# A graph layer with routed experts on one core: ScalarE clears the sums and runs four chunks ahead, and the two kinds of owner products become one pass

## The chip, the cores and the metric

The kernel is written in Bass for one core of a Trainium2 chip. A core has five engines that work through their own instruction streams and meet through semaphores: TensorE (PE in the profile, with its weight loads as PEld), VectorE (DVE), ScalarE (ACT), GpSimd (POOL) and SyncE (SP), which here only issues DMAs. PE writes to PSUM; DVE and ACT take results from there. The metric is the device time in microseconds (us) of one launch; lower is better. Each kernel is timed in several runs, and one further execution is profiled.

## The reference, cut to what matters

```python
def reference(x, src, dst, ...):                 # x: 3125 x 256, 50000 edges sorted by dst
    # graph layer on n = layernorm(x)
    Q, K, V = n @ Wq + bq, n @ Wk + bk, n @ Wv + bv        # 8 heads of 32
    s = einsum('nhc,nhc->nh', Q, K) / sqrt(32)
    alpha = leaky_relu(s[src] + s[dst], 0.2)               # with a loop at every node
    a = softmax of alpha over the edges of one dst
    attn = segment_sum(V[src] * a, dst)
    h = batch_norm(n + attn @ Wo + bo)
    h = batch_norm(h + relu(h @ W1 + b1) @ W2 + b2)
    x = x + h
    # experts on f = layernorm(x): 6 experts, the best 2 of each node
    logits = softmax(relu(f @ router_w1 + router_b1) @ router_w2 + router_b2)
    top_w, top_i = top_k(logits, 2);  w = softmax(top_w)
    out_e = relu(relu(f @ w1_e + b1_e) @ w2_e + b2_e) @ w3_e + b3_e
    return x + sum over the two experts of w * out_e
```

All arrays are float32 apart from the indices.

## The kernel before

The program is a row of blocks, one behind the other; each opens with an instruction stream for every engine it needs, and all engines join at its end. The blocks are: the projection (`plan_and_project`), the edges (`run_steps`, the longest), the merge of the attention (`merge_attention`), the feed-forward part (`feed_forward`), the routing (`route_nodes`) and the experts (`run_experts`). The order on each engine is written out by hand; nothing plans it.

**The projection.** The 3125 nodes are 25 tiles (`NT`) of 128. Their rows come in four groups (`XGROUPS`: tiles 0 to 3, 4 to 11, 12 to 17, 18 to 24), each by one or two DMAs from SP. DVE clears some small buffers, converts indices that GpSimd made with iota (lines 344 to 353), and then takes each group's statistics (line 357), aggregates them (363) and adds epsilon (365). ACT issues eight small DMAs of edge borders (lines 269 and 272), then takes the square root of the group's variance (`std`, line 277), and DVE makes scale and offset of it (370 to 372). For each tile j, ACT normalizes (`normalize`, line 285), PE transposes (480), ACT evacuates the transpose (`evacuate`, 293), PE multiplies with the three weight matrices (`product`, 489), DVE adds the biases and reduces the scores (`heads`, 380 to 382), ACT keeps the scores (`keep_s`, 297), GpSimd keeps the transposed rows (256) and SP stores the row. ACT's loop over j has in it, in this order: evacuate j, the square root of the next group (at j = 0, 8 and 14), normalize j + 2, keep the scores of j - 2. PE transposes tile j + 1 ahead of the product of tile j. At j = 6, 12, 14, 16 and 18 PE has extra products that find each edge tile's place.

GpSimd also clears `home`, the sums of the edges block: 26 x 272 float32 on each partition, in one memset at line 251, which stands ahead of its copies of the tiles. `home` is first used in the next block.

**The routing.** The tiles are worked in seven chunks of four tiles (`CHUNKS`, `MC`; the last has one). ACT scales and shifts the transposed rows of a chunk (`shift_y`, line 1678, two instructions, into the half k = m % 2 of `y`), PE transposes them back (1771), DVE adds them to x (1880) and takes the statistics for the layer norm (1884 to 1889), ACT the square root (`ln_std`, 1685), DVE the reciprocal and the negated mean (1895, 1896), then DVE normalizes the first two tiles of the chunk (1902) and ACT the others (`scale_x2`, 1707). PE transposes the result (1781), ACT copies it (`copy_x2T`, 1692), PE multiplies with the router's first matrix (1789), ACT takes the ReLU (`router_relu`, 1698) and PE multiplies with the second (`logits`, 1796). PE's order for chunk m is: transposes of the normalized chunk m, transposes of y for chunk m + 3, logits of m - 1, router product of m. `shift_y` of chunk m waits until PE has transposed chunk m - 2, which had the same half of `y`. ACT's order for chunk m is:

```python
        for m, k, tiles in chunks:
            if m + 3 < CHUNKS:
                shift_y(*chunks[m + 3])
            copy_x2T(m, k, tiles)
            if m + 2 < CHUNKS:
                ln_std(*chunks[m + 2])
            if m + 1 < CHUNKS:
                scale_x2(*chunks[m + 1])
            router_relu(m, k, tiles)
```

After the last logits, DVE finds the best two experts of each node and its slot (lines 1913 to 1971), while PE and ACT compute all experts for tiles 22 and 23 (`ALLJ`), which are not routed. A slot number is split into a column (hi, 50 of them) and a lane (lo, 128). There are 2 x 25 = 50 pairs of choice and tile. For each pair DVE makes a one-hot row of hi (`hi1`, line 1974, all pairs at once), the same times the node's lane in its tile (`hiP`, 1977, the lane codes), and a one-hot row of lo (`lo1`, 1980, in five groups of ten pairs). ACT makes the hi rows times the pair's number (`second_hot`, 1741, one instruction a pair, 12 + 12 + 26 of them between its other work). PE then multiplies, with lo of a pair as the weights, first the 50 lane codes and then the 50 numbered rows (1849), each pass into its own 50 columns of one PSUM tile. DVE meanwhile does small operations (1983 to 2000), waits for the products, and copies them (2003) to make the lists by which the experts block gathers and scatters rows.

**The experts.** PE first finishes two experts for tiles 22 and 23 (line 1500: 16 products of the first layer, 16 of the second), then works through 28 tiles of routed rows.

Of the kernel before, what the change touches and what calls it, by code (L numbers as in the profile page):

```python
# [17 lines left out]
BF16 = mybir.dt.bfloat16  # L18
# [116 lines left out]
def plan_and_project(nc, a, io, keep, plan, nodes, home):  # L135
# [32 lines left out]
    opens = plan["opens"]  # L168
    iotaI = a.sb("iotaI", [P, P], I32)
# [11 lines left out]
    ident_ready = a.sem("ident_ready")  # L181
    var_ready = a.sem("var_ready")
# [57 lines left out]
    def _(pool):  # L240
        nc.gpsimd.iota(tileI[:], pattern=[[TC, TCH]], base=0, channel_multiplier=1).then_inc(iotas, 1)
# [9 lines left out]
        nc.gpsimd.memset(home[:], 0.0)  # L251
# [10 lines left out]
    def _(act):  # L262
# [32 lines left out]
        def keep_s(j):  # L295
            act.wait_ge(row_ready, j + 1)
            nc.scalar.copy(sTab[:, j, :], qkv[:, j % 2, 3 * D:]).then_inc(s_kept, 1)
# [4 lines left out]

        std(0)
        normalize(0)
        normalize(1)
        for j in range(NT):
            evacuate(j)
            if j == 0:
                std(1)
            if j == 8:  # L310
                std(2)
            if j == 14:
                std(3)
            if j + 2 < NT:
                normalize(j + 2)
            if j >= 2:
                keep_s(j - 2)
            if j == 13:
                act.wait_ge(picked, 2)
                nc.scalar.copy(dst[:], psPick[0][:, 0:STEPS]).then_inc(dst_kept, 1)  # L320
            if 17 <= j < 20:
                keep_pick(("prev", "first", "final")[j - 17], HEADS, (j - 17) * 32)
            if j == 20:
                keep_pick("isLast", P, 0, 3)
# [1196 lines left out]
def route_nodes(nc, a, io, keep, wts, routed):  # L1521
# [48 lines left out]
    hi1 = a.sb("hi_hot", [P, 2, 2 * NT, SLOTC], BF16)  # L1570
    hiP = a.sb("hi_lane", [P, 2 * NT, SLOTC], BF16)
# [69 lines left out]
    HOTG = 10  # L1641
# [27 lines left out]
    def _(act):  # L1669
# [46 lines left out]
        scale_x2(*chunks[0])  # L1716
        for m, k, tiles in chunks:
            if m + 3 < CHUNKS:
                shift_y(*chunks[m + 3])
            copy_x2T(m, k, tiles)  # L1720
            if m + 2 < CHUNKS:
                ln_std(*chunks[m + 2])
            if m + 1 < CHUNKS:
                scale_x2(*chunks[m + 1])
            router_relu(m, k, tiles)
# [12 lines left out]
        def second_hot(lo, hi):  # L1738
            act.wait_ge(hi_ready, 1)
            for i in range(lo, hi):  # L1740
                nc.scalar.activation(hi1[:, 1, i, :], hi1[:, 0, i, :], ACT.Copy, scale=float(i + 1)).then_inc(hiA_ready, 1)
# [19 lines left out]
        second_hot(24, 2 * NT)  # L1761

    @block.tensor
    def _(pe):
# [78 lines left out]
        for n in range(2):  # L1843
            for i in range(2 * NT):
                if n == 0:
                    pe.wait_ge(lo_ready, i // HOTG + 1)
                else:
                    pe.wait_ge(hiA_ready, i + 1)
                last = nc.tensor.matmul(psOwner[:, n * SLOTC:(n + 1) * SLOTC], lo1[:, i, :], hiP[:, i, :] if n == 0 else hi1[:, 1, i, :],
                                        start=(i == 0), stop=(i == 2 * NT - 1))  # L1850
# [3 lines left out]
    def _(dve):  # L1854
# [119 lines left out]
        c.link(nc.vector.tensor_tensor(hi1[:, 0, :, :], bcast(iota16[:, 0:SLOTC].unsqueeze(1), [P, 2 * NT, SLOTC]),  # L1974
                                       bcast(hi16[:].unsqueeze(2), [P, 2 * NT, SLOTC]), ALU.is_equal))
        apart(dve, hi_ready)
        nc.vector.tensor_scalar(hiP[:], hi1[:, 0, :, :], lane[:, 0:1], None, ALU.mult).then_inc(hiP_ready, 1)
        for g in range(0, 2 * NT, HOTG):
            t = slice(g, g + HOTG)
            nc.vector.tensor_tensor(lo1[:, t, :], bcast(iota16[:].unsqueeze(1), [P, HOTG, P]),  # L1980
                                    bcast(lo16[:, t].unsqueeze(2), [P, HOTG, P]), ALU.is_equal).then_inc(lo_ready, 1)
# [362 lines left out]
```

## Time and profile before

| | us |
|---|---|
| median of 3 runs | 1062.4 |
| their range | 1061.2 to 1063.79 |
| the profiled execution | 1063.11 |
| its span, first to last instruction | 1061.4 |

| engine | busy us | share of the span |
|---|---|---|
| PE | 825.7 | 78% |
| PEld | 537.1 | 51% |
| DVE | 697.4 | 66% |
| ACT | 512.8 | 48% |
| POOL | 533.2 | 50% |

The projection takes the first 103 us of the span, the routing the stretch from 793 to 870 us, the experts the rest from there. The shares of busy time are means over blocks with different limits, so the stretches are read one by one. Most of POOL's time is the gathering of rows by indirect DMAs in the edges block. In the timeline a row stands for one instruction or for several alike that follow each other (their count behind the x); the bracket at its end tells how long the engine had idled and what ended that. SPq and ACTq are the issues of DMAs by these engines.

### The profile page before, as it was taken

What the parts mean: (1) busy time and instruction counts of PE and PEld (TensorE: products, weight loads), DVE (VectorE), ACT (ScalarE), POOL (GpSimd) and SP (SyncE); (2) the same over time, 40 slices, a digit from 0 to 9 for tenths busy, and PEclk for the clock granted to TensorE, in tenths of its full rate; (3) what the DMA queues carried; (4) which work ended last, traced back from release to release, by engine and by line L of the source; (5) the groups of instructions that cost most, each with busy time, mean ns of one, the idle gap of its engine ahead of it and who ended that gap; (6) DMA issues with size and microseconds to landing.
All of it is one profiled execution on the core that took longest, in us unless ns stands there. A gap on an engine that the chain in (4) does not pass through costs nothing. (4 is left out here: it accounts for less than half of the span.)

```text
span 1061.4 us, 17121 instructions
## 1 busy us (share of the span) xinstructions
PE 825.7 (78%) x3738; PEld 537.1 (51%) x3738; DVE 697.4 (66%) x1829; ACT 512.8 (48%) x1288; POOL 533.2 (50%) x566
## 2 busy tenths in 40 slices
PE   4997458568878887787887774889986989999960
PEld 2554235335545544444544442434445668888850
DVE  7865458658989888788788887862237571532227
ACT  2332766456776765666665640222216544444430
POOL 3101777777777777777777731400000014777740
PEclk9999558878898889989788988889997999999995
DMA  6101774444444444444444420054001102322229
GB/s 191 47 31 62 213 147 111 112 114 111 115 111 110 116 110 113 118 111 116 112 111 111 108 67 0 1 189 140 0 0 60 65 11 63 97 92 93 85 62 340
DMA packets 64379, 105.23 MB, mean 99 GB/s; under 512 B 17855, under 2 KB 46042, under 8 KB 64282
## 3 DMA queue, kind: packets, MB, share of 16 engines
q0 software_dynamic: 24480, 68.56, 23.8%
q1 hardware_dynamic: 38934, 35.60, 10.5%
q8 instruction: 33, 0.54, 0.2%
q14 instruction: 64, 0.52, 0.2%
q10 hardware_dynamic: 868, 0.00, 0.1%
HBM read 86.90 MB, written 16.41 MB: 97 GB/s over the span
## 5 line engine op out<-in xcount | busy, mean ns | idle before, releaser
L670 POOL DMA_INDIRECT steps_rows<-node_table,plan_step_srcI x410 | 392.2, 957 | 133.8 <-issue 115.2
L1126 PE MATMUL steps_psHome<-steps_rows,steps_hotHome 128*128 128x272 f32 x832 | 308.1, 485 | 61.9 <-DVE edges_home L878 36.3
L878 DVE TENSOR_TENSOR edges_home<-edges_home,steps_psHome 128x272 f32 x416 | 179.9, 432 | 86.7 <-PE steps_psHome L1126 57.7
L1126 PEld LDWEIGHTS steps_psHome<-steps_rows,steps_hotHome 128*128 128x128 f32 x832 | 154.4, 219 | 144.6 <-DVE edges_home L878 86.4
L735 ACT ACTIVATE steps_away<-plan_iota,plan_negRel 128x128 bf16<-128x128 f32 x416 | 132.0, 389 | 0.0
L957 DVE TENSOR_TENSOR steps_rows<-steps_rows,steps_psExp 128x1024 f32<-128x1024 f32 x104 | 126.3, 1214 | 0.3 <-ACT steps_psExp L764 0.3
L2097 POOL DMA_INDIRECT experts_xg<-x_rows,dense_gatherI x50 | 56.3, 1126 | 94.5 <-POOLq L2315 76.9
L772 ACT CAST steps_hotHome<-steps_hot 128x512 f32<-128x512 bf16 x104 | 64.2, 617 | 62.8 <-PE steps_psHome L1126 62.8
L758 ACT COPY steps_hotT<-steps_psHot 128x512 bf16<-128x512 bf16 x104 | 55.8, 587 | 32.4 <-PE steps_psHot L1083 32.4
L489 PE MATMUL project_psQKV<-nodes_wqkv,project_xnT_ring 128*128 128x512 f32 (+1 forms) x200 | 70.5, 497 | 0.1
L2103 POOL DMA_INDIRECT expert_rows<-experts_zo,dense_scatterI x50 | 50.0, 1000 | 36.4 <-DVE experts_zo L2172 29.6
L738 ACT ACTIVATE steps_hot<-steps_away 128x512 bf16<-128x512 bf16 x104 | 65.5, 629 | 3.3
L2172 DVE TENSOR_TENSOR experts_zo<-experts_psE,dense_eb 128x256 f32<-128x256 f32 x50 | 21.2, 424 | 56.8 <-PE experts_psE L2241 56.8
L2164 DVE COPY experts_wbuf<-dense_ew 128x1028 f32 x28 | 20.0, 716 | 53.0 <-ACT experts_h L2135 52.2
L2135 ACT ACTIVATE experts_h<-experts_psB,experts_wbuf 128x256 f32<-128x256 f32 (+1 forms) x56 | 25.2, 450 | 59.9 <-PE experts_psB L2228 59.8
L1426 ACT ACTIVATE ffn_hidden<-ffn_psF,all_b 128x512 f32<-128x512 f32 (+1 forms) x28 | 17.7, 633 | 70.8 <-PE ffn_psF L1438 70.4
L1474 DVE SCALAR_TENSOR_TENSOR all_xnT<-ffn_psY,all_b,all_xnT 128x512 f32 (+2 forms) x14 | 9.5, 682 | 62.7 <-PE ffn_psY L1449 62.7
L489 PEld LDWEIGHTS project_psQKV<-nodes_wqkv,project_xnT_ring 128*128 128x128 f32 x200 | 36.9, 194 | 27.0 <-issue 25.5
L1438 PE MATMUL ffn_psF<-all_xnT,all_w 128*128 (+2 forms) x112 | 46.1, 566 | 4.8 <-DVE all_xnT L1466 4.8
L1076 PE MATMUL steps_psJoin<-all_ident,steps_ss 128*128 128x128 f32 x26 | 8.9, 344 | 52.4 <-ACT steps_ss L748 51.2
L2241 PE MATMUL experts_psE<-dense_ew,experts_h 128*128 x200 | 48.5, 383 | 0.9 <-ACT experts_h L2135 0.5
L1092 PEld LDWEIGHTS steps_psD<-steps_s_parts,steps_hotT 128*128 128x128 bf16 x416 | 33.7, 104 | 29.8 <-issue 18.5
(352 smaller groups left out, 1375.3 us busy)
## 6 DMA issues: line engine op xcount, KB each, us to landing
edges_x_rows<-node_table SPq DMA_DIRECT2D x768, 1.0 KB
steps_rows<-node_table,plan_step_srcI POOLq DMA_INDIRECT x410
experts_z<-expert_rows SPq DMA_DIRECT2D x10, 512.0 KB, 7.5
node_table<-project_qkv SPq DMA_DIRECT2D x25, 132.0 KB, 1.8
dense_xN<-in_x_dram SPq DMA_DIRECT2D x1, 3072.0 KB
dense_ew<-in_L_ffn_expert_w_dram SPq DMA_DIRECT2D x4, 768.0 KB
x_rows<-route_x SPq DMA_DIRECT2D x6, 512.0 KB, 2.9
out_dram<-dense_xN SPq DMA_DIRECT2D x6, 512.0 KB
```

The source lines that it names most:

```text
L489: last = nc.tensor.matmul(psQKV[j % 2][:, lo:hi], xnT_ring[:, j % 2, c * P:(c + 1) * P], wqkv[:, c, lo:hi], start=(c == 0), stop=(c == DC ...
L670: pool.indirect_dma_start(rows[b % RING][:, s, 0:ROW], None, io["table"], bass.IndirectOffsetOnAxis(plan["srcI"][:, b * SB + s:b * SB + s ...
L735: last = nc.scalar.activation(away[:, g % 2, s, :], plan["iota"][:], ACT.Abs, bias=plan["negRel"][:, bass.ds(x * SB + g * G + s, 1)])
L738: nc.scalar.activation(hot16[:, k, g, :, :], away[:, g % 2, :, :], ACT.Relu, bias=1.0, scale=-1.0).then_inc(hot_ready, 1)
L758: nc.scalar.copy(hotT[:, g % 2, :, :], psHot[g % 2][:]).then_inc(hotT_ready, 1)
L772: nc.scalar.copy(hotHome[:, g % 2, :, :], hot16[:, k, g, :, :]).then_inc(home_hot_ready, 1)
L878: nc.vector.tensor_tensor(h, h, psHome[(k * SB + s) % BANKS][:, 0:HOME], ALU.add).then_inc(home_added, 1)
L957: nc.vector.tensor_tensor(v, v, ex, ALU.mult).then_inc(msg_ready, 1)
L1126: nc.tensor.matmul(psHome[(k * SB + s) % BANKS][:, 0:HOME], hotHome[:, s // G % 2, s % G, :], rows[k][:, s, :], start=True, stop=True).the ...
L2097: pool.indirect_dma_start(xg[:, i % GRING, b, :], None, io["x2"], bass.IndirectOffsetOnAxis(gatherI[:, col:col + 1], 0)).then_inc(gathered ...
L2103: pool.indirect_dma_start(io["mixed"], bass.IndirectOffsetOnAxis(scatterI[:, col:col + 1], 0), zo[:, i % 2, b, :], None).then_inc(zo_out[i ...
L2241: last = nc.tensor.matmul(psE[col % 2][:, 0:D], h2[:, i % 2, c, b * P:(b + 1) * P], ew3[:, bass.ds(e, 1), c, :].rearrange("p a n -> p (a n ...
```

## The change

The edit has three parts. In the projection, GpSimd's memset of `home` goes; GpSimd clears a single column `zero` as its first instruction, and ACT copies that column over `home` in four pieces of 128 x 1768, behind the kept scores at j = 4, 6, 9 and 11. In the routing, `shift_y` of chunk 3 stands ahead of ACT's loop, and in the loop the chunk four ahead is shifted between `scale_x2` and `router_relu`, where before the chunk three ahead was shifted at the head of the loop. For the owner products, the lane codes and the numbered rows of a pair now lie side by side in `hiP`, so one product of 100 columns takes the place of two of 50; the four pairs of tiles 22 and 23 are left out of the products, of ACT's rows and of the lo rows; the lo rows come in groups of 11, 11, 11, 12 and 1 pairs.

```diff
@@ plan_and_project
+    zero = a.sb("zero", [P, 1])
+    zero_ready = a.sem("zero_ready")
...
     def _(pool):
+        nc.gpsimd.memset(zero[:], 0.0).then_inc(zero_ready, 1)
         nc.gpsimd.iota(tileI[:], pattern=[[TC, TCH]], base=0, channel_multiplier=1).then_inc(iotas, 1)
...
-        nc.gpsimd.memset(home[:], 0.0)
...
+        flat = home[:].rearrange("p a d -> p (a d)")
+        CLEAR = (NT + 1) * HOME // 4
+
+        def clear(n):
+            nc.scalar.copy(flat[:, n * CLEAR:n * CLEAR + CLEAR], bcast(zero[:, 0:1], [P, CLEAR]))
+
+        act.wait_ge(zero_ready, 1)
         std(0)
         normalize(0)
         normalize(1)
...
                 normalize(j + 2)
             if j >= 2:
                 keep_s(j - 2)
+            if j in (4, 6, 9, 11):
+                clear((4, 6, 9, 11).index(j))
@@ route_nodes
-    hi1 = a.sb("hi_hot", [P, 2, 2 * NT, SLOTC], BF16)
-    hiP = a.sb("hi_lane", [P, 2 * NT, SLOTC], BF16)
+    hi1 = a.sb("hi_hot", [P, 2 * NT, SLOTC], BF16)
+    hiP = a.sb("hi_codes", [P, 2 * NT, 2, SLOTC], BF16)
...
-    HOTG = 10
+    ROUTED = [k * NT + j for k in range(2) for j in range(NT) if j not in ALLJ]
+    HOTG = ((0, ALLJ.start // 2), (ALLJ.start // 2, ALLJ.start), (ALLJ.stop, ALLJ.stop + 11), (ALLJ.stop + 11, NT + ALLJ.start), (NT + ALLJ.stop, 2 * NT))
...
         scale_x2(*chunks[0])
+        shift_y(*chunks[3])
         for m, k, tiles in chunks:
-            if m + 3 < CHUNKS:
-                shift_y(*chunks[m + 3])
             copy_x2T(m, k, tiles)
             if m + 2 < CHUNKS:
                 ln_std(*chunks[m + 2])
             if m + 1 < CHUNKS:
                 scale_x2(*chunks[m + 1])
+            if m + 4 < CHUNKS:
+                shift_y(*chunks[m + 4])
             router_relu(m, k, tiles)
...
-            for i in range(lo, hi):
-                nc.scalar.activation(hi1[:, 1, i, :], hi1[:, 0, i, :], ACT.Copy, scale=float(i + 1)).then_inc(hiA_ready, 1)
+            for i in ROUTED[lo:hi]:
+                nc.scalar.activation(hiP[:, i, 1, :], hi1[:, i, :], ACT.Copy, scale=float(i + 1)).then_inc(hiA_ready, 1)
...
-        second_hot(24, 2 * NT)
+        second_hot(24, len(ROUTED))
...
-        for n in range(2):
-            for i in range(2 * NT):
-                if n == 0:
-                    pe.wait_ge(lo_ready, i // HOTG + 1)
-                else:
-                    pe.wait_ge(hiA_ready, i + 1)
-                last = nc.tensor.matmul(psOwner[:, n * SLOTC:(n + 1) * SLOTC], lo1[:, i, :], hiP[:, i, :] if n == 0 else hi1[:, 1, i, :],
-                                        start=(i == 0), stop=(i == 2 * NT - 1))
+        for n, i in enumerate(ROUTED):
+            pe.wait_ge(hiA_ready, n + 1)
+            pe.wait_ge(lo_ready, [lo <= i < hi for lo, hi in HOTG].index(True) + 1)
+            last = nc.tensor.matmul(psOwner[:, 0:2 * SLOTC], lo1[:, i, :], hiP[:, i, :, :].rearrange("p a s -> p (a s)"),
+                                    start=(n == 0), stop=(n == len(ROUTED) - 1))
...
-        nc.vector.tensor_scalar(hiP[:], hi1[:, 0, :, :], lane[:, 0:1], None, ALU.mult).then_inc(hiP_ready, 1)
-        for g in range(0, 2 * NT, HOTG):
-            t = slice(g, g + HOTG)
-            nc.vector.tensor_tensor(lo1[:, t, :], bcast(iota16[:].unsqueeze(1), [P, HOTG, P]),
-                                    bcast(lo16[:, t].unsqueeze(2), [P, HOTG, P]), ALU.is_equal).then_inc(lo_ready, 1)
+        nc.vector.tensor_scalar(hiP[:, :, 0, :], hi1[:], lane[:, 0:1], None, ALU.mult).then_inc(hiP_ready, 1)
+        for lo, hi in HOTG:
+            t = slice(lo, hi)
+            nc.vector.tensor_tensor(lo1[:, t, :], bcast(iota16[:].unsqueeze(1), [P, hi - lo, P]),
+                                    bcast(lo16[:, t].unsqueeze(2), [P, hi - lo, P]), ALU.is_equal).then_inc(lo_ready, 1)
```

## Rows read from the trace of the kernel before

**Rows 1.** Chain that ended last, first pieces: start us, us, what.

```profile
870.72 5.38 PE experts_psA L1500 x16
876.09 3.45 PE experts_psB L1500 x16
```

**Rows 2.** Timeline, projection's front: start us, us, engine, line, operation, out<-in.

```profile
2.62 5.99 POOL L251 MEMSET edges_home<- 128x7072 f32 x1
3.10 5.55 DVE L344 TENSOR_SCALAR project_stepOfI<-project_stepOfI 128x16 int32<-128x16 int32 x1
4.33 4.01 ACTq L272 DMA_DIRECT2D project_nextI<-in_dst_dram  x4
8.38 1.28 ACT L277 ACT_TABLE_LOAD   x1 [8.38 <-issue]
9.62 1.40 DVE L357 BATCH_NORM_STATS2 project_x_stats<-edges_x_rows 128x6 f32<-128x256 f32 x4
11.66 0.21 ACT L277 ACTIVATE project_x_std<-project_x_var 128x4 f32<-128x4 f32 x1 [2.01 <-DVE project_x_var L365]
12.71 2.71 DVE L357 BATCH_NORM_STATS2 project_x_stats<-edges_x_rows 128x6 f32<-128x256 f32 x8 [0.23 <-DMA edges_x_rows<-in_x_dram]
16.34 0.21 ACT L277 ACTIVATE project_x_std<-project_x_var 128x8 f32<-128x8 f32 x1 [2.01 <-DVE project_x_var L365]
```

**Rows 3.** DMA issues, 0 to 60 us: count, KB each, us to landing.

```profile
edges_x_rows<-in_x_dram SPq DMA_DIRECT2D x1, 512.0 KB, 3.9
```

**Rows 4.** Timeline, the products of tiles 0 and 1.

```profile
14.47 4.72 PE L489 MATMUL project_psQKV<-nodes_wqkv,project_xnT_ring 128*128 128x512 f32 x8
19.25 2.75 PE L489 MATMUL project_psQKV<-nodes_wqkv,project_xnT_ring 128*128 128x512 f32 x8
```

**Rows 5.** One line's instructions, line 708: count, ns min/median/max, forms.

```profile
L708 ACT COPY edges_x_rows<-plan_dst_of_step x7: 402/617/621, 103.1 to 114.2; 128x512 f32<-128x512 f32 x6, 128x256 f32<-128x256 f32 x1
```

**Rows 6.** Timeline, projection, around tiles 4 and 9.

```profile
26.83 0.20 ACT L297 COPY all_sTab<-project_qkv 128x8 f32<-128x8 f32 x1 [0.91 <-DVE project_qkv L382]
30.45 2.75 PE L489 MATMUL project_psQKV<-nodes_wqkv,project_xnT_ring 128*128 128x512 f32 x8
43.62 0.36 ACT L293 COPY project_xnT_ring<-project_psT 128x256 f32<-128x256 f32 x1
46.08 2.75 PE L489 MATMUL project_psQKV<-nodes_wqkv,project_xnT_ring 128*128 128x512 f32 x8
```

**Rows 7.** Waits, 812 to 840 us: who <- for whom: us in total, times, longest.

```profile
PE route_psY L1771 <- ACT route_y L1678: 3.3, 3, 1.3
```

**Rows 8.** Windows, one round: length, busy us of PE, PEld, DVE, ACT, POOL; clock, DMA.

```profile
818.70:824.60 5.90, 4.59 (x30) 3.35 (x29) 4.41 (x18) 4.14 (x9) 0.00 (x0) 1.00 0.26 89
```

**Rows 9.** Timeline, routing, chunks 4 and 5.

```profile
821.43 1.28 DVE L1880 TENSOR_TENSOR dense_xN<-dense_xN,route_psY 128x512 f32<-128x512 f32 x2 [1.01 <-PE route_psY L1771]
825.40 0.73 DVE L1902 TENSOR_SCALAR route_x<-dense_xN,route_ln_mv,route_ln_rstd 128x256 f32<-128x256 f32 x2 [0.23 <-DVE route_ln_negmean L1896]
828.43 1.04 PE L1781 MATMUL route_psX<-all_ident,route_x 128*128 128x128 f32 x8
```

**Rows 10.** Timeline, routing's end, and first line 851 in the edges block.

```profile
107.67 0.43 DVE L851 TENSOR_SCALAR plan_edge<-edges_x_rows 128x508 bf16<-128x508 f32 x1
...
854.64 2.76 DVE L1974 TENSOR_TENSOR route_hi_hot<-route_iota,route_hi 128x2500 bf16<-128x2500 bf16 x1 [0.15 <-DVE route_hi L1971]
857.55 0.87 DVE L1977 TENSOR_SCALAR route_hi_lane<-route_hi_hot,route_lane 128x2500 bf16<-128x2500 bf16 x1
858.34 7.09 DVE L1980 TENSOR_TENSOR route_lo_hot<-route_iota,route_lo 128x1280 bf16<-128x1280 bf16 x5
864.53 3.59 ACT L1741 ACTIVATE route_hi_hot<-route_hi_hot 128x50 bf16<-128x50 bf16 x26
865.75 2.62 PE L1849 MATMUL route_psY<-route_hi_hot,route_lo_hot 128*128 128x50 bf16 x50
868.10 0.17 DVE L2000 TENSOR_TENSOR dense_expert_share<-route_share 128x12 f32<-128x12 f32 x1
```

More of the change, by code:

```diff
@@ L1973, in _ @@
         apart(dve, slot_ready)
-        c.link(nc.vector.tensor_tensor(hi1[:, 0, :, :], bcast(iota16[:, 0:SLOTC].unsqueeze(1), [P, 2 * NT, SLOTC]),
+        c.link(nc.vector.tensor_tensor(hi1[:], bcast(iota16[:, 0:SLOTC].unsqueeze(1), [P, 2 * NT, SLOTC]),
                                        bcast(hi16[:].unsqueeze(2), [P, 2 * NT, SLOTC]), ALU.is_equal))
         apart(dve, hi_ready)
-        nc.vector.tensor_scalar(hiP[:], hi1[:, 0, :, :], lane[:, 0:1], None, ALU.mult).then_inc(hiP_ready, 1)
-        for g in range(0, 2 * NT, HOTG):
-            t = slice(g, g + HOTG)
-            nc.vector.tensor_tensor(lo1[:, t, :], bcast(iota16[:].unsqueeze(1), [P, HOTG, P]),
-                                    bcast(lo16[:, t].unsqueeze(2), [P, HOTG, P]), ALU.is_equal).then_inc(lo_ready, 1)
+        nc.vector.tensor_scalar(hiP[:, :, 0, :], hi1[:], lane[:, 0:1], None, ALU.mult).then_inc(hiP_ready, 1)
[3 more added lines that the diff above has]
+                                    bcast(lo16[:, t].unsqueeze(2), [P, hi - lo, P]), ALU.is_equal).then_inc(lo_ready, 1)
         late = slice(EFULL, ETILES)
```

## The prediction, made before the changed kernel ran

> **What bounds the kernel now.** I read the chain that ended last first. It begins at 870.67, where the last of the program's blocks (the experts) starts, and never leaves that block; its first pieces are [rows 1]. Every block ends in a barrier that all engines join, so each block has its own chain, and what one block gains passes to the end in full unless a later block loses it again. The change touches two blocks: the projection (0 to 103 us) and the routing (793 to 870 us). For these I read the timeline stretch by stretch, then the waits.
>
> The projection's front is bound by DVE and ACT. GpSimd's memset of the sums runs from 2.62 to 8.61, and DVE's conversion at line 344, of 16 columns only, from 3.10 to 8.65: it ends when the memset ends [rows 2]. Everything behind it on DVE is late by that, down to the first statistics at 9.62. ACT had its table at 8.38 + 1.28 = 9.66 and got its first square root at 11.66. From tile 1 on PE goes from product to product; one takes 2.75 us, and a little for the transposes [rows 4, 6].
>
> In the routing's first part PE waits three times, 3.3 us in sum, for ACT's shifted rows y [rows 7]: ACT computes y of chunk m + 4 only behind the router's ReLU of chunk m, PE transposes it ahead of the next router product, and that product releases the next ReLU. In one whole round of 5.9 us PE has 4.59 us of work, DVE 4.41, ACT 4.14 [rows 8]: none is full, the round is a ring of waits.
>
> The routing's end is shared by DVE and ACT. DVE makes the one-hot rows (2.76 us), the lane codes (0.87), five groups of lo rows (7.09), then small operations until 868.27. The owner products end at 868.37, paced by ACT, which makes the last 26 of its 50 rows between 864.53 and 868.12, 0.138 us each [rows 10].
>
> **The change, part by part.**
>
> *The memset leaves GpSimd.* Without it DVE's 5.55 us become about the 0.15 of such a small operation, so DVE reaches the first statistics at 9.62 - 5.4 = 4.2. Their data then decide: the program's first DMA, 3.9 us to landing [rows 3], so about 5. From the statistics to the square root it took 11.66 - 9.62 = 2.04, so the root could start at 7. ACT is not ready before 9.66: its own DMA issues hold it till 8.34, then comes the table load [rows 2]. Both lie beside the memset and touch none of its data, so the root comes at 9.66, 2.0 us earlier. Next is late: the second group of rows. DVE waited for its DMA until 12.71, and ACT's second root at 16.34 follows from that alone; it stands in ACT's queue ahead of tile 2's normalization, done some 0.7 us behind it. Tile 0's product, 14.47 to 19.19 at well over half as long again as the next (4.72 against 2.75 us for as many products, so most of it at the 1.2 GHz level) [rows 4], moves to 12.47 to 17.19. PE transposes tile 2 ahead of tile 1's product, which so starts at about 17.45 instead of 19.25: 1.8 us. The tiles behind keep their distances. Bounds: 2.0 by ACT; 1.35 if the clock still rises when it did, towards 18.4, with 0.9 us of tile 1 at half pace; zero, should another wait hold the front.
>
> *ACT clears, four copies of 128x1768.* No row has that width. The copy at line 708, which also reads one column repeatedly, took 0.617 for 128x512 and 0.402 for 128x256 [rows 5], 0.84 ns a column: 0.617 + 1256 x 0.84 ns = 1.67 us each, 6.7 in all. What covers it: at tile 4 ACT is through with its scores at 27.03, and the evacuation behind the clear (0.36) must be done at 30.45, when its product starts: room for 3.06 us. Tiles 6 and 11 have the same pattern. At tile 9, where ACT is catching up, the evacuation started at 43.62 and the clear pushes in ahead of it: room for 46.08 - 0.36 - 43.62 = 2.1 us [rows 6]. All four fit: I take 0. Bounds: nothing gained beyond the memset's removal, and 1 us lost for each us by which a clear outgrows its room. The new wait, on a tiny memset that is GpSimd's first instruction, is over before ACT has issued its DMAs; ACT's first square root is queued behind it.
>
> *The routing order.* y of chunk m + 4 is now computed ahead of the ReLU of chunk m, in the time in which ACT waited for the router. Its own wait (transposes of chunk m + 2) is met a round before. So PE's three waits go: -3.3. What is late next is DVE: its add of chunk 5 waited 1.01 us for those transposes, and DVE can't come forward by more than that. So its half of chunk 4's normalized rows comes at 825.40 - 1.01 = 824.39 and takes 0.73, and PE, 0.2 behind, transposes them at 825.35 instead of 828.43 [rows 9]. Gain 3.1 us; from there to the end of the logits the order is unchanged. The cost: on ACT the ReLU stands behind y. ACT's 4.14 us of a round leave it 0.4 to spare within PE's 4.59, so over a round it isn't late; at the loop's start it may be. Bounds: 2.0, if one wait (1.3, the longest) stays in another form, and 3.3.
>
> *The owner products.* DVE: 46 x 128 columns in five groups instead of 50 x 128. A group of 1280 costs 7.09 / 5 = 1.42, nearly all of it per column, so four rows fewer save 512 / 1280 x 1.33 = 0.53. The lane codes are written with gaps now (50 of every 100 columns). Bounds: 0.87 as before, 2.76 at the pace of the one-hot rows with as many columns. The scaled copy with gaps at line 851 did 508 columns in 0.43, faster than that pace (2.76 / 2500 x 508 = 0.56) [rows 10]; I take 0.87. ACT: 46 rows, of which the last stretch has 22 instead of 26: 4 x 0.138 = 0.55 earlier, 867.57. PE: 0.052 a product now (2.62 / 50), and at twice the columns at most double that, below ACT's 0.138; so the last product still follows ACT, 0.25 behind: 867.82. DVE's small operations end at 868.27 - 0.53 = 867.74. Both move alike: 0.55 us. Bounds: -1.35 with the slow lane codes, 0.65.
>
> By the Trainium skill (VectorE: DVE Perf Modes, What auto-detection actually checks) a single-source operation keeps its fastest mode if all tensors are 16-bit with step one and the outermost counts are even. 50 rows of 50 meet that, so by it the gaps cost nothing; by the one-hot rows' pace the sum would be 1.9 us smaller.
>
> **Sum.** 1.8 + 3.1 + 0.55 = 5.45 us. The profiled execution took 1063.1 (its span of 1061.4 and 1.7 around it), so it would be 1057.7. The median of the runs is 1062.4, 0.7 below it: 1057.0.
>
> **Rivals.**
>
> 1. *The gapped lane codes run at one column a cycle.* +1.89 on DVE, which then leads to the end: 5.45 - 1.89 = 3.56, 1058.9. For it: no row has this shape and type. Against it: line 851.
>
> 2. *The tensor clock at the experts' start.* There the first 16 products take 5.38 us and the next 16, of the same size, 3.45 [rows 1]: PE starts at the lower level, behind 2.3 us of idling, and gets the higher one later. Now PE does 46 products instead of 100 ahead of that, and waits for ACT between most of the last 22. If the second 16 run at the lower level too, it costs 5.38 - 3.45 = 1.9: 1058.9. If already the first 16 run at the higher, the block gains as much: 1055.1. Against both: the stretch of idling is unchanged. The Trainium skill says (TensorE: Matmul & The Clock Gate, Part 1: The HAM clock gate) that the lower level is the default and activity lifts it; by that rule the thinner pass speaks against the change.
>
> 3. *The memset was not what held the front*, or the first rows land later: only the routing gains, 3.65: 1058.8. For it: no row shows the conversion without the memset beside it. Against it: 8.61 and 8.65 end together.
>
> 4. *Slower: the clears outgrow their room.* ACT works in order, so a clear of T us holds the evacuation behind it, and PE's next product with that. The rooms sum to 3 x 3.06 + 2.1 = 11.28; the loss is 4T - 11.28 and outweighs the gain from T = 4.2 on, 2.5 times my estimate. If one clear took what GpSimd needed for all of it (5.99), the loss would be 12.7 and the time 1062.4 + 12.7 - 5.45 = 1069.6. For it: no row of that width. Against it: line 708's two widths.
>
> **How the numbers follow.** The forecast 0.58, rival 1 0.10, rival 2 0.16 (half each way), rival 3 0.12, rival 4 0.04. The likeliest is 1057.0; its own bounds, 2.0 + 3.3 + 0.65 = 5.95 and 1.35 + 2.0 + 0.5 = 3.85, make 1056.4 to 1058.6. Rivals 1 to 3 alone end between 1055.1 and 1058.9, two slow ones together at 1060.8. With half a us below for the runs' own spread the range is 1054.5 to 1060.8. A difference below 0.2% (2.1 us, so 1060.3 to 1064.5) can't be told from no change: two slow rivals together, or the low bounds with one, end there, 0.10. Slower is rival 4 or its like, 0.04. Faster 0.86.
>
> **What would show it.** The conversion at line 344 well under 1 us; ACT's first square root at about 9.7, its second still at 16.3; tile 1's product at 17.5. Four ACT copies of 1.7 us, and no new wait of PE for the evacuations behind them. The routing's block begins 1.8 us earlier. PE's waits for y gone, and the last logits 3.1 us nearer that block's start. Lane codes at 0.87, five lo groups in 6.56, and the owners' copy 0.55 us nearer the lane codes. The experts' first and second 16 products at 5.4 and 3.5. I am wrong if the first square root stays above 11, if products wait behind a clear, if DVE keeps its old pace in the routing though its wait is gone, or if the sum is spent again in the blocks that the change doesn't touch.

## The result, and the profile after

The changed kernel takes 1058.5 us (median of 8 runs, 1056.6 to 1060.2), the kernel before 1063.2 in the runs beside it: a recorded ratio of 0.9961, interval 0.9951 to 0.9971 (the two medians alone give 0.9956). The profiled execution took 1058.55, with a span of 1056.8 us; of the 4.6 us between the two spans the stages that the change edits gave 3.8; the experts' start took 0.8 back, and code in which nothing changed gave the other 1.7. The table splits both spans, and those of the experiments that follow, into the same six stages (us). Each runs from the start of one row to that of the next: first DVE row of the edges block, first DVE row of the routing block, one-hot rows, owners' copy, the experts' second 16 products, end. Each kernel has one profiled execution.

| kernel | projection | blocks between | routing to one-hot rows | to owners' copy | to second 16 products | to the end |
|---|---|---|---|---|---|---|
| before | 103.13 | 689.85 | 61.66 | 13.77 | 7.52 | 185.47 |
| changed | 102.53 | 689.47 | 58.44 | 13.83 | 8.34 | 184.19 |
| clears alone | 102.28 | 690.46 | 61.58 | 13.79 | 7.52 | 185.07 |
| order alone | 102.51 | 689.36 | 58.45 | 13.77 | 7.52 | 184.39 |
| owner pass alone | 103.59 | 689.17 | 62.22 | 13.86 | 8.23 | 184.43 |
| one wait | 101.99 | 689.14 | 58.44 | 13.33 | 8.54 | 184.56 |
| two passes | 104.12 | 688.94 | 58.42 | 13.25 | 8.62 | 184.95 |
| root later | 100.53 | 689.42 | 58.43 | 13.34 | 7.52 | 184.26 |
| warm front | 101.35 | 690.34 | 58.42 | 13.35 | 7.52 | 184.22 |
| warm experts | 103.32 | 689.94 | 58.44 | 13.33 | 5.83 | 184.04 |
| fewer issues | 99.83 | 690.76 | 60.02 | 13.34 | 8.74 | 184.21 |
| all warm | 99.09 | 690.35 | 58.47 | 13.34 | 5.83 | 184.12 |
| all warm, root first | 101.72 | 689.70 | 58.45 | 13.33 | 5.83 | 184.67 |

Column by column from before to changed: -0.60, -0.38, -3.22, +0.06, +0.82, -1.28. The second and the last belong to code in which nothing changed, and nothing shows them to be a gain of the change: over the thirteen kernels the blocks between differ by 1.8 us and the end by 1.4, though none of the edits is in either.

The projection's front of the changed kernel, the answer to [rows 2] and [rows 4] (timeline: start, us, engine):

```profile
3.10 0.18 DVE L355 TENSOR_SCALAR project_stepOfI<-project_stepOfI 128x16 int32<-128x16 int32 x1
3.96 5.05 ACTq L274 DMA_DIRECT2D project_nextI<-in_dst_dram  x4
6.51 0.17 DVE L376 TENSOR_SCALAR project_x_var<-nodes_meanvar 128x4 f32<-128x4 f32 x1
9.10 1.28 ACT L279 ACT_TABLE_LOAD   x1 [9.10 <-issue]
10.39 0.20 ACT L279 ACTIVATE project_x_std<-project_x_var 128x4 f32<-128x4 f32 x1
13.20 5.36 PE L500 MATMUL project_psQKV<-nodes_wqkv,project_xnT_ring 128*128 128x512 f32 x8
13.36 2.71 DVE L368 BATCH_NORM_STATS2 project_x_stats<-edges_x_rows 128x6 f32<-128x256 f32 x8 [2.15 <-DMA edges_x_rows<-in_x_dram]
16.98 0.21 ACT L279 ACTIVATE project_x_std<-project_x_var 128x8 f32<-128x8 f32 x1 [3.93 <-DVE project_x_var L376]
18.61 2.75 PE L500 MATMUL project_psQKV<-nodes_wqkv,project_xnT_ring 128*128 128x512 f32 x8
```

DVE's conversion shrank from 5.55 us to 0.18, and the variance is done at 6.7. But ACT issued its DMAs until 9.01, not 8.34, and loaded its table only then: the root gained 1.27 us, not 2.0. Then tile 0's product took 5.36 instead of 4.72, and tile 1's followed straight behind it (18.56, 18.61), 0.64 earlier than before and not 1.8. The second group's rows came 0.65 later than before, and with them the second root; here that is hidden behind tile 0's product.

The clears and the product behind the third of them, beside [rows 6]:

```profile
26.30 1.66 ACT L309 COPY edges_home<-project_zero 128x1768 f32<-128x1768 f32 x1
42.98 1.66 ACT L309 COPY edges_home<-project_zero 128x1768 f32<-128x1768 f32 x1
44.55 0.37 ACT L295 COPY project_xnT_ring<-project_psT 128x256 f32<-128x256 f32 x1
45.45 2.75 PE L500 MATMUL project_psQKV<-nodes_wqkv,project_xnT_ring 128*128 128x512 f32 x8
```

All four take 1.66 us. The evacuation that the third one pushes back to 44.55 is through at 44.92, half a us ahead of its product.

The routing order. PE's wait for y in the changed kernel's whole router (who, for whom: us in total, times, longest), and one round of it (window: length, busy us of PE, PEld, DVE, ACT, POOL; clock, DMA share, GB/s):

```profile
PE route_psY L1784 <- ACT route_y L1690: 8.1, 2, 4.6
```

```profile
814.66:819.35 4.69, 4.69 (x30) 3.53 (x29) 4.20 (x16) 4.32 (x9) 0.00 (x0) 1.00 0.33 112
```

The three waits of [rows 7] are gone; the two left are the block's start. The round fell from 5.9 us [rows 8] to 4.69, and PE is busy through all of it.

The routing's end and the experts' start, beside [rows 10] and [rows 1]:

```profile
853.35 0.87 DVE L1987 TENSOR_SCALAR route_hi_codes<-route_hi_hot,route_lane 128x2500 bf16<-128x2500 bf16 x1
854.14 6.56 DVE L1990 TENSOR_TENSOR route_lo_hot<-route_iota,route_lo 128x1408 bf16<-128x1408 bf16 x5
859.66 4.57 PE L1859 MATMUL route_psY<-route_hi_codes,route_lo_hot 128*128 128x100 bf16 x46
860.34 3.05 ACT L1754 ACTIVATE route_hi_codes<-route_hi_hot 128x50 bf16<-128x50 bf16 x22
864.27 0.26 DVE L2013 COPY route_owner<-route_psY 128x100 f32<-128x100 f32 x1 [0.74 <-PE route_psY L1859]
866.58 6.20 PE L1511 MATMUL experts_psA<-dense_x2T,dense_ew 128*128 128x256 f32 x16 [2.34 <-PEq L2325]
```

Lane codes and lo groups cost what was predicted to the hundredth. But the last product ends at 864.23, 0.84 us behind ACT's last row (863.39), where it was 0.25 behind before, and DVE now waits 0.74 us for it. The experts' first 16 products take 6.20 us, not 5.38.

Three questions follow: why the front gave 0.6 and not 1.8, why the pass gave nothing, and whether the slower first 16 products are the pass's doing.

### The profile page after: what moved, and what is told of

The parts are those of the page before. It is cut to its first block and busy times, and to the rows that moved or that the text cites. A ratio compares the mean times of both kernels' runs of the same rounds, so it can differ in the third digit from the quotient of the medians.

```text
span 1056.8 us, 17059 instructions
## 1 busy us (share of the span) xinstructions
PE 822.3 (78%) x3684; PEld 534.6 (51%) x3684; DVE 691.7 (65%) x1829; ACT 518.9 (49%) x1288; POOL 527.4 (50%) x566
## 5 line engine op out<-in xcount | busy, mean ns | idle before, releaser
L1137 PE MATMUL steps_psHome<-steps_rows,steps_hotHome 128*128 128x272 f32 x832 | 302.8, 478 | 65.0 <-DVE edges_home L889 38.6
L258 POOL COPY all_xnT<-project_xnT_ring 128x256 f32 (+1 forms) x25 | 10.3, 413 | 81.2 <-ACT project_xnT_ring L295 81.2
```

Of the source, the lines that this page charges most:

```text
L1137: nc.tensor.matmul(psHome[(k * SB + s) % BANKS][:, 0:HOME], hotHome[:, s // G % 2, s % G, :], rows[k][:, s, :], start=True, stop=True).the ...
```

## The experiments

**Clears alone.** The kernel before with only the change of the projection (tiny memset, ACT's four clears, no memset of the sums).

> The kernel before with the first part alone: POOL's memset of home gone, four ScalarE copies in its place. Theory A (a low level of TensorE's clock until a fixed moment): the product of tile 0 starts some 1.3 us earlier (at 13.2 instead of 14.47) but runs at half pace until about 18.5 whatever it starts with, so the product of tile 1 starts near 18.6 instead of 19.25 and the kernel gains 0.6 us (1062.5 beside 1063.1). Rival B (the second group's rows of x, 0.65 us later in the changed kernel, hold the front): the product of tile 1 then moves with the second square root, which should stand where the rows land: if these land at 12.7 as before, the gain is the predicted 1.8 us (1061.3); if at 13.4, 0.6. What was on record before the result said 1.8.

Measured: 1062.0 against 1062.8 us, ratio 0.999 (0.9975 to 1.0006), which can't be told from no change. Its timeline:

```profile
9.39 0.21 ACT L279 ACTIVATE project_x_std<-project_x_var 128x4 f32<-128x4 f32 x1
12.20 3.96 PE L500 MATMUL project_psQKV<-nodes_wqkv,project_xnT_ring 128*128 128x512 f32 x8
17.26 0.21 ACT L279 ACTIVATE project_x_std<-project_x_var 128x8 f32<-128x8 f32 x1 [5.21 <-DVE project_x_var L376]
18.02 0.44 PE L491 MATMUL project_psT<-all_ident,project_xn 128*128 128x128 f32 x2 [1.86 <-ACT project_xn L287]
18.29 2.83 PE L500 MATMUL project_psQKV<-nodes_wqkv,project_xnT_ring 128*128 128x512 f32 x8
```

A falls as stated: tile 0's product ran at half pace for a shorter time, so there is no fixed moment. B has this execution: the rows landed late, the second root came at 17.26, and PE waited 1.86 us for tile 2's normalization behind it. Both limits are there, and the later one counts.

The trace tells when the half pace ends. Its first entry of the granted clock, at full speed, begins at 14.50 us here, at 18.31 in the kernel before and at 18.33 in the changed kernel, each time within tile 0's product. Ahead of that moment tile 0's pairs of weight loads in the changed kernel follow each other at 0.85 us, behind it those of tile 1 at 0.43: half the pace. A us of work done ahead of the rise so saves half a us behind it, and tile 1's start comes earlier by half of what tile 0's start gains plus half of what the clock's rise gains. For the changed kernel that is half of 1.27, with the rise where it was: 0.63 by this count, 0.64 in the trace. For order alone it is half of 1.22, by the rise alone: 0.61 by the count and in the trace. Measured against the kernel before, the count is right to about 0.01 us in all eight executions without filler products at the front in which PE goes straight from tile 0's product to tile 1's. So an earlier start is worth half of itself if the clock rises no earlier. What sets the moment of the rise, 14.50 to 19.35 us in the kernels without these fillers, is not shown.

**Order alone.** ACT's `shift_y` four chunks ahead, nothing else.

> The kernel before with ScalarE's shift of y four chunks ahead, nothing else. Theory: the three waits of 3.3 us of PE for y go, rounds of 5.89 us become 4.4, and the last logits come 3.1 to 3.2 us nearer to the start of the block: 1060.0 beside 1063.1. Rival (the gain of the whole came from elsewhere, for instance from the clock): under 1.5 us.

Measured: 1059.6 against 1062.8, ratio 0.9969 (0.9955 to 0.9983): 3.2 us by the medians, and 3.21 from the block's start to the one-hot rows in the table (3.22 in the changed kernel). So the other parts add nothing to this stage.

**Owner pass alone.** The kernel before with the owner products' part only.

> The kernel before with the owner products of one pass alone. Theory: no gain in the pass (lane codes to the owners' copy 10.9 us, as before, since the last 22 products come 0.165 us apart and not at ScalarE's 0.139), and the first 16 products of the experts fall wholly into the low clock level (6.2 us, not 5.4): 0.0 to +0.9 us, 1063.1 to 1064.0. Rival (the longer low level at the experts' start has nothing to do with the pass): 5.4 us there and a time within 0.3 of before. What was on record before the result said -0.55 us.

Measured: 1062.8 against 1062.8, ratio 1.000 (0.9987 to 1.0013); one-hot rows to owners' copy 13.86 (13.77 before), first 16 products 6.08. The pass by itself gains nothing, just as in the whole change. Its routing stage is 0.56 us longer than before, and the granted clock from 792 to 812 us is lower, 0.57 against 0.66; more on that isn't shown.

**One wait.** In the changed kernel:

```diff
-            pe.wait_ge(hiA_ready, n + 1)
-            pe.wait_ge(lo_ready, [lo <= i < hi for lo, hi in HOTG].index(True) + 1)
+            if i in [lo for lo, hi in HOTG]:
+                pe.wait_ge(lo_ready, [lo for lo, hi in HOTG].index(i) + 1)
+            pe.wait_ge(hiA_ready, n + 1)
```

> The changed kernel with one edit: TensorE waits for a group of the position codes once, ahead of the group's first product, instead of in front of each product; the wait for ScalarE's row stays. Theory (two waits in front of a product make the chain from ScalarE's row to the next product longer than the 0.139 us that a row takes): products then follow the rows, the last one ends 0.25 us behind the last row instead of 0.84, and from the lane codes to the owners' copy 10.3 us instead of 10.92; 1057.9 beside 1058.5. Rival (the pace is that of a product of 100 columns): 10.9 as in the changed kernel, no gain.

Measured: 1057.1 us, ratio to before 0.9938 (0.992 to 0.9957). Its timeline:

```profile
858.77 4.09 PE L1860 MATMUL route_psY<-route_hi_codes,route_lo_hot 128*128 128x100 bf16 x46
859.46 3.06 ACT L1754 ACTIVATE route_hi_codes<-route_hi_hot 128x50 bf16<-128x50 bf16 x22
862.90 0.26 DVE L2014 COPY route_owner<-route_psY 128x100 f32<-128x100 f32 x1 [0.24 <-PE route_psY L1860]
865.21 6.40 PE L1511 MATMUL experts_psA<-dense_x2T,dense_ew 128*128 128x256 f32 x16 [2.34 <-PEq L2326]
```

The same products of 100 columns now end 0.34 us behind ACT's last row (862.52) instead of 0.84, and the stage fell by 0.50. So the second wait ahead of each product was most of the cost, by estimate 0.5 / 22 = 0.02 us for each product that follows a row just made. The edit also puts the wait that is left ahead of the one for ACT's row; which of the two, number or order, counts is not separated. The first 16 products stayed slow.

**Two passes.** The same 46 pairs, but first all lane codes (one wait a group), then ACT's rows.

> The changed kernel's lane codes and groups (46 pairs), but the owner products in two passes again, the first over the lane codes, the second over ScalarE's rows, one wait each. Theory (the thin single pass is what lengthens the low level at the experts' start): first 16 products 5.4 us as before and not 6.1 to 6.4, lane codes to owners' copy 10.3 to 10.5 us; so about 0.9 us less than the kernel with one wait, near 1056.1. Rival (the length of the low level has another cause, for instance where the stretch falls in time): 6.1 to 6.4 us, and the time of the kernel with one wait.

Measured: 1058.3, ratio 0.9965 (0.995 to 0.998). The stage to the owners' copy is 13.25, 0.08 better than with one pass, and the last product ends 0.25 us behind ACT's last row: no more than 0.1 us is left for the width. The first 16 products took 6.48, so my theory on them falls. Windows over the experts' start (length, busy us of PE, PEld, DVE, ACT, POOL; clock, DMA share, GB/s) of the kernel before, the changed one, and root later, a single-pass kernel:

```profile
868.40:871.60 3.20, 0.88 (x4) 0.84 (x5) 2.26 (x12) 0.00 (x0) 0.26 (x1) 1.00 0.00 0
871.60:875.20 3.60, 3.60 (x11) 2.83 (x10) 0.87 (x2) 0.84 (x2) 2.99 (x3) 0.53 0.23 63
```

```profile
864.20:867.50 3.30, 0.96 (x3) 0.84 (x3) 2.30 (x12) 0.00 (x0) 0.30 (x1) 0.60 0.00 0
867.50:871.80 4.30, 4.30 (x12) 3.37 (x11) 0.83 (x2) 0.84 (x2) 3.39 (x4) 0.52 0.27 65
```

```profile
861.70:865.00 3.30, 0.98 (x5) 0.91 (x6) 2.35 (x12) 0.00 (x0) 0.36 (x1) 1.00 0.01 2
865.00:868.50 3.50, 3.50 (x10) 2.79 (x9) 0.77 (x2) 0.84 (x2) 2.89 (x3) 0.51 0.21 57
```

In the kernel before the granted clock falls to 0.5, the 1.2 GHz level, at 871.6, 0.9 us into the 16 products, and is back at 875.1: the first four and the last four run at 2.4 GHz. In the changed kernel it falls at 864.8, ahead of the 16, and is back at 871.7: only the last four run at 2.4 GHz. The ten executions without filler products at this place fall into these two groups. In one the clock falls 3.0 to 3.4 us behind the last owner product and the 16 take 5.38 us (before, clears alone, order alone, root later, warm front); in the other it falls 0.4 to 1.4 us behind it and they take 6.08 to 6.60 (owner pass alone, changed, one wait, two passes, fewer issues). Both are there with one pass and with two. One wait, root later, warm front and fewer issues even have the same instructions in both blocks, and took 6.40, 5.38, 5.38 and 6.60.

**Root later.** ACT's second root behind the normalizing of tile 3 (all of the first group) instead of ahead of tile 2's, in the kernel with one wait.

> The kernel with one wait for a group, and ScalarE's second square root moved from ahead of the normalizing of tile 2 to behind that of tile 3. Theory (the start of tile 1's product is the later of two ends: tile 0's product, at the low level for a time that differs from run to run, and the second root, which waits for the second group's rows): with the root out of the way tile 1's product starts where tile 0's ends, between 16.2 and 18.6 by the low levels seen so far, and not at the root's end plus 1 us; gain 0 to 1.9 us on the kernel with one wait, some 0.6 in the mean. Rival (only the rows hold): tile 1's product still starts 1 us behind the root.

Measured: 1059.6 (1055.2 to 1063.0), ratio 0.9973 (0.9955 to 0.9992). The profiled execution, the fastest of its ten:

```profile
12.38 4.17 PE L500 MATMUL project_psQKV<-nodes_wqkv,project_xnT_ring 128*128 128x512 f32 x8
16.61 2.75 PE L500 MATMUL project_psQKV<-nodes_wqkv,project_xnT_ring 128*128 128x512 f32 x8
```

Tile 1's product starts where tile 0's ends, as the theory said, though the second root, at 15.85, is near enough here that the rival is not far off; all warm below settles it. The median shows no gain: it is 2.5 us above that of one wait, in another comparison. Why, and why its runs lie 8 us apart, one profile doesn't show.

**Warm front.** The later root, and ahead of tile 0's transposes:

```diff
+        for n in range(40):
+            nc.tensor.matmul(psQKV[1][:, 0:P], ident[:], ident[:], start=True, stop=True)
```

> The kernel with the later root, and 40 products of the identity with itself on TensorE ahead of tile 0's transposes, whose results nothing reads. Theory (half pace of the first products is TensorE's clock level and goes once the engine has been busy for a while): tile 0's product takes 2.7 us, tile 1's starts near 15.9, 0.3 to 2.7 us earlier than without; 1055.5 or less. Rival (the half pace comes from the weights or rows still landing, not from the clock): tile 0's product takes 4 to 5.4 us as before, no gain, and 1.6 us lost if the filler products end late.

Measured: 1058.8, ratio 0.9965 (0.9951 to 0.998).

```profile
2.76 11.02 PE L517 MATMUL project_psQKV<-all_ident 128*128 128x128 f32 x80 [2.76 <-POOL all_ident L252]
14.56 2.82 PE L500 MATMUL project_psQKV<-nodes_wqkv,project_xnT_ring 128*128 128x512 f32 x8 [0.33 <-ACT project_xnT_ring L295]
17.43 2.75 PE L500 MATMUL project_psQKV<-nodes_wqkv,project_xnT_ring 128*128 128x512 f32 x8
```

The half pace is the clock: behind a busy PE the same product takes 2.82 us (and 2.82 from 10.65 on in all warm below, so it isn't rows or weights that land late). The expected 1055.5 is missed. The 40 fillers were too many: they end at 13.78, and tile 0's product starts 4.15 us behind its first root (10.41) instead of 2.81 as in the changed kernel, which costs a good part of what the clock gives.

**Warm experts.** Nine products of 512 columns behind the owner products, in the kernel with one wait.

> The kernel with one wait for a group, and nine products of 512 columns behind the owner products, in the time in which TensorE is idle ahead of the experts, whose results nothing reads. Theory (the low level at the start of the experts comes from the thin and empty stretch before it): the first 16 products take 3.5 to 4.5 us, not 6.4; 1.9 to 2.9 us gained on the kernel with one wait, near 1054.6. Rival (the level falls during the owner products themselves, so what follows comes too late): 6.0 to 6.4 us again, and up to 1.8 us lost, since the nine then run at half pace.

Measured: 1056.2, ratio 0.9946 (0.9929 to 0.9962).

```profile
864.83 2.10 PE L1864 MATMUL route_psX<-route_lo_hot 128*128 128x512 bf16 x9
867.34 3.69 PE L1511 MATMUL experts_psA<-dense_x2T,dense_ew 128*128 128x256 f32 x16 [0.40 <-PEq L2328]
```

The clock did not fall there, the first 16 took 3.69, and the stage is 5.83 us instead of 7.52 to 8.74. Against one wait that is 2.7 us in the profiled executions; the medians, from separate comparisons, differ by 0.9 only. In this execution the projection took 1.3 us more and the blocks between 0.8 more than with one wait, neither of which the edit touches.

**Fewer issues.** One wait, the later root, and `nextI`'s four transfers issued by SP behind the third group of rows instead of by ACT ahead of its first root.

> The kernel with one wait and the later root, and the four transfers of nextI issued by SyncE, behind the third group of rows, instead of by ScalarE ahead of its first root. Theory (what held the first root in the changed kernel is ScalarE's own eight issues, which ended at 8.0 to 11.2 us and differ from run to run, and not the variance, done at 6.7): issues end near 4.5, the table load near 6, the first root near 7 and in all runs alike, tile 0's transposes near 8.3; tile 0's product then starts near 9.5 and at half pace takes 4 to 5.4; tile 1's starts at 13.5 to 15, against 16.4 to 18.6 so far: 2 to 3 us gained on the changed kernel's front, with the 0.5 of the owner products near 1055.5. Rival (the rows or weights land too late for an earlier start): tile 0's product not before 12, no gain.

Measured: 1058.3, ratio 0.995 (0.9935 to 0.9966).

```profile
2.11 3.42 ACTq L275 DMA_DIRECT2D project_prevI<-in_dst_dram  x4
6.59 1.28 ACT L280 ACT_TABLE_LOAD   x1 [6.59 <-DVE project_x_var L377]
7.89 0.20 ACT L280 ACTIVATE project_x_std<-project_x_var 128x4 f32<-128x4 f32 x1
10.70 5.15 PE L501 MATMUL project_psQKV<-nodes_wqkv,project_xnT_ring 128*128 128x512 f32 x8
15.90 2.75 PE L501 MATMUL project_psQKV<-nodes_wqkv,project_xnT_ring 128*128 128x512 f32 x8
834.41 5.39 PE L1512 MATMUL route_psX<-dense_x2T,dense_ew 128*128 128x256 f32 x16
```

The root comes at 7.89, held by the variance and the table, and tile 1's product 2.7 us earlier than in the changed kernel. The median is 2.8 us above the expected 1055.5. The profiled execution lost the gain elsewhere, and the table says where: the blocks between took 690.76 us (changed: 689.47), the routing 60.02 (58.44), the experts' start 8.74. In the routing it is the last row above: 16 products of the all-experts in 5.39 us, with a granted clock of 0.67 over them (834.40 to 839.60). Whether the other five runs lost theirs in the same way isn't shown.

**All warm, with the root later and first.** Fewer issues, 20 fillers at the front, nine behind the owner products; the second kernel has the second root in its old place.

> The same with 20 filler products of the identity ahead of tile 0's transposes and the nine behind the owner products, whose results nothing reads. Theory: as with fewer issues, tile 0's product 2.7 to 4 us instead of 4 to 5.4 (1 us) and the first 16 products of the experts 3.5 to 3.7 instead of 5.4 to 6.4 (1.7 to 2.7): near 1052.5. Rival (the end of the experts, whose last 50 us differ by some 1 us from run to run, takes the gain back): 1055 as with fewer issues.

> The same as all_warm with the second root in its old place, ahead of the normalizing of tile 2. Theory (tile 1's product is the later of tile 0's end and the second root plus 1 us): with tile 0 ended near 12.5, the root holds: tile 1's product starts at 16.9 to 18.3, 1 us behind the root, and 3 to 4 us of the front's gain are lost against all_warm: near 1056. Rival (the later root costs something elsewhere, as its median with one wait suggested: 1059.6 against 1057.0): the time of all_warm or less.

Measured: 1053.8 us for the first, ratio to before 0.9917 (0.9902 to 0.9932); 1056.8 for the second, 0.994 (0.9925 to 0.9955). The products of tiles 0, 1 and 2 of the first, with its second root between them, then the products of tiles 0 and 1 of the second, with tile 2's transposes between them:

```profile
10.65 2.82 PE L501 MATMUL project_psQKV<-nodes_wqkv,project_xnT_ring 128*128 128x512 f32 x8 [0.33 <-ACT project_xnT_ring L296]
13.52 2.75 PE L501 MATMUL project_psQKV<-nodes_wqkv,project_xnT_ring 128*128 128x512 f32 x8
15.13 0.21 ACT L280 ACTIVATE project_x_std<-project_x_var 128x8 f32<-128x8 f32 x1 [3.36 <-DVE project_x_var L377]
17.91 2.82 PE L501 MATMUL project_psQKV<-nodes_wqkv,project_xnT_ring 128*128 128x512 f32 x8 [1.42 <-DVE project_qkv L394]
```

```profile
10.38 2.82 PE L501 MATMUL project_psQKV<-nodes_wqkv,project_xnT_ring 128*128 128x512 f32 x8
15.75 0.44 PE L492 MATMUL project_psT<-all_ident,project_xn 128*128 128x128 f32 x2 [2.54 <-ACT project_xn L288]
16.02 4.52 PE L501 MATMUL project_psQKV<-nodes_wqkv,project_xnT_ring 128*128 128x512 f32 x8
```

With the root ahead PE idles 2.54 us for tile 2's rows, and the granted clock is 0.62 behind that (16.00 to 20.50): 4.52 us for tile 1, which starts 1.03 us behind the second root (14.99). With the root later tile 1's product starts ahead of the second root, so the rows hold it no more. DVE holds PE instead, but one tile later, since its first bias addition stands behind the second group's statistics. Of these kernels all warm is the fastest: 10 us below before, and 4.7 below the changed kernel by the medians of separate comparisons. Against fewer issues, in the same comparison, the two groups of fillers gain 4.5 us by the medians (2.7 to 3.7 were expected).

## Why the prediction was right, and where it was not

The time (1057.0 forecast, 1054.5 to 1060.8) holds the measured 1058.5, and the sign and most of the size are the routing order's. Step by step:

- *The memset and the conversion*: right. 0.18 us without the memset beside it, and the first statistics start at 4.66, so rival 3 falls. By the Trainium skill (SBUF — State Buffer, SBUF: two separate sides) VectorE, in a mode that uses two ports, and GpSimd share a pair of ports that one instruction holds to its end while the other is blocked. 5.55 us against 0.18 agree with it.
- *The front, 1.8 us predicted, 0.64 found*: the failed term. Two numbers were taken from one execution as if they were fixed. ACT's eight DMA issues ended at 8.34 in the profile before and at 9.01 in the changed kernel, and so the root came 1.27 us earlier and not 2.0; in the seven kernels with the new front that keep them they ended between 8.0 (clears alone) and 11.15 (two passes, whose root came at 12.53, later than before's 11.66). And tile 0's product took 4.72 there; where no fillers run it takes 3.96 to 5.36, by where the clock rises. In the changed kernel it rose where it did before (18.33, 18.31), so the 1.27 were worth half. Tile 1's product began at 19.25, 18.64 and 19.71 with the old front (before, order alone, owner pass alone) and at 18.29, 18.61, 18.09, 19.41 and 20.20 with the new one and the root in place (clears alone, changed, one wait, warm experts, two passes): means 19.20 and 18.92, 0.3 us apart. Neither the bound of 2.0 by ACT nor the 1.35 by the clock had this in it; the bound of zero had. The 1.35 is too high in itself, since it keeps tile 0's product at 4.72: with the rise unmoved, a root 2.0 us earlier is worth 1.0.
- *The clears*: right. 1.66 us against 1.67 estimated, and no new wait of PE; rival 4 falls.
- *The routing order, 3.1*: right, 3.2, alone and in the whole. DVE's wait and the distance to the last logits went as worked out.
- *The owner pass, 0.55 predicted, -0.06 found*: DVE's and ACT's terms were right, and rival 1 falls: the lane codes take 0.87 with gaps. That agrees with the rule of the Trainium skill cited there (VectorE: DVE Perf Modes, What auto-detection actually checks). PE's term failed: I priced the product (its columns) and not the instructions ahead of it. The diff put a second wait into each turn; with it gone the stage gained 0.50.
- *The experts' start*: put at nothing in the sum, +0.82 found. It is rival 2's mechanism, the clock, in a size between its cases. Rival 2 had read the rows wrong: in the kernel before the 16 products don't start at the lower level, the clock is still at full for their first 0.9 us. It counted the thinner pass as a reason for a slower start; the runs don't bear this out, since both lengths came with one pass and with two. Nor do they rule it out: with one pass four executions of six were long, with two passes one of four. The same instructions gave 6.40, 5.38, 5.38 and 6.60 us. By the Trainium skill (TensorE: Matmul & The Clock Gate, What's actually happening) how many products run slow at a start differs from run to run of the same kernel. The four times agree with that.

So of the predicted 5.45 us the front and the pass gave 1.8 less than forecast (0.60 and -0.06 instead of 2.35), the experts' start took 0.8, and 1.66 us came from stages that the change doesn't touch. That the profiled total is only 0.9 us off is in part luck: without these 1.66 us it would be 2.5 off.

## What to carry to other kernels

When the start of a program is shortened, look at what each engine issues ahead of its first use there, and take its end from several executions: a gap that one trace shows as free (ACT ready at 9.66 for a root at 11.66) can be gone in the next. Where PE's first products run at the lower level, count an earlier start as half, unless the clock rises earlier too. Price the waits ahead of an instruction that follows another engine's stream one by one; wait for a group once. And where PE waits a few us between dense stretches, products that nothing reads can keep its clock: here they took 1.7 to 2.9 us off one place, against 3.2 for the reordering.

## What was not expected of the hardware

- A second wait, long satisfied, between the wait for a fresh row of another engine and the product cost some 0.02 us, by the estimate from 0.50 us over 22 products.
- In the projection's front a window reads full speed while products run at half pace: the one below is from within the changed kernel's 5.36 us (length, PE busy, clock, DMA share, GB/s). The trace has no entry of the clock ahead of 18.33 there, and a window without one reads 1.00. The duration of equal products is the better witness.

```profile
15.00:16.00 1.00, 1.00 (x3) 1.00 1.08 339
```

- Issuing small transfers held ACT 5.9 to 9.0 us for eight of them (8.00 - 2.10 in clears alone, 11.15 - 2.11 in two passes). By the Trainium skill (DMA: Bandwidth & Descriptors, Issuing engines are not separate DMA queues) spreading the issues over engines saves only the issuing sequencer's time, usually small beside the transfer. Here that time was what held the first root, and moving four of them let it come at 7.89 instead of 10.39. What makes it differ by 3 us between executions is open.
